# Vision tower with a state-space layer and experts: order of the first loads, and which landed stores GpSimd looks for

### Which function is being tuned?

```
patches = img.reshape(B, 3, 14, 14, 14, 14)...reshape(B, 196, 588)
h = concat([cls, patches @ W.T + b], 1) + pos             # 128 x 197 x 128
h = h + s5(layernorm(h))       # states: a[t] = lambda * a[t-1] + Bbar u[t]; y = 2 Re(C a) + D u
x = layernorm(h)
probs = softmax(x @ w_gating); expert = argmax(probs)     # 6 experts
gate = top1 / (top1 + top2 + eps)
h = h + gate * gelu(layernorm(x) * gamma @ w1[expert]) @ w2[expert]
```

### What does the change do?

SyncE issues the fourth piece of patches ahead of the identity. ScalarE issues the loads of constants and places after its work of step one, and VectorE copies the triangle and the bases at the end of its step two. TensorE makes the small product for the gate ahead of the first embedding. GpSimd looks for landed stores ahead of its first store of a tile, and for those of the tile two before; it has no look in tiles 0 and 1.

```
             load_token(2)
+            load_token(3)
             sp.dma_start(ident, consts[:, C_ID:C_ID + 128]).then_inc(ident_landed, 16)
-            load_token(3)
...
+            setup_gating()
             embed(1, 0)
-            setup_gating()
             setup_operands()
...
             act.dma_start(rhs_s[:, :, E:PROD], c_ph).then_inc(cph_landed, 16)
-            act.dma_start(cst[:, C_TRI:C_PLACE], consts[:, C_TRI:C_PLACE]).then_inc(consts_landed, 16)
-            act.dma_start(cst[:, C_PLACE:C_END], consts[:, C_PLACE:C_END]).then_inc(places_landed, 16)
...
-            for q in range(U):
+            step(1, 0)
+            act.dma_start(cst[:, C_TRI:C_PLACE], consts[:, C_TRI:C_PLACE]).then_inc(consts_landed, 16)
+            act.dma_start(cst[:, C_PLACE:C_END], consts[:, C_PLACE:C_END]).then_inc(places_landed, 16)
+            for q in range(1, U):
                 step(q + 1, q)
...
-            dve.wait_ge(consts_landed, 16)
-            dve.tensor_copy(tri[:], cst[:, C_TRI:C_TRI + 128])
-            dve.tensor_copy(base[:, 0, :], cst[:, C_BASE:C_BASE + E])
...
+                if m == 2:
+                    dve.wait_ge(consts_landed, 16)
+                    dve.tensor_copy(tri[:], cst[:, C_TRI:C_TRI + 128])
+                    dve.tensor_copy(base[:, 0, :], cst[:, C_BASE:C_BASE + E])
...
                 pool.sem_inc(pool_passed, 1)
+                if not (fixed and k < 2):
+                    pool.wait_ge(stored[(v - 2) % V], (g if v < 2 else g + 1) * (16 * TJ))
+                    pool.sem_inc(results_left, 1)
                 for j in range(TJ):
                     if last:
                         pool.wait_ge(last_parts, j + 1)
                     pool.indirect_dma_start(
...
-                    if j == 1 and not (fixed and k == 0):
-                        pool.wait_ge(stored[(v - 1) % V], (g if v < 1 else g + 1) * (16 * TJ))
-                        pool.sem_inc(results_left, 1)
```

### What did one profiled run look like?

How to read it: one execution, slowest core, us unless ns; L and a number is a source line. 1 busy time by engine, 2 the same in 40 slices (tenths; PEclk the granted TensorE clock), 3 DMA queues, 4 the chain that set the end, 5 groups by cost and what they waited for, 6 DMA issues and landing times.

```text
span 840.7 us, 21864 instructions
## 1 busy us (share of the span) xinstructions
PE 809.8 (96%) x6216; PEld 757.5 (90%) x6216; DVE 676.7 (80%) x3001; ACT 472.7 (56%) x1050; POOL 584.9 (70%) x739
## 2 busy tenths in 40 slices
PE   8999999999999999999999899999999999999980
PEld 7999999999999999999999778888888888888870
DVE  6688888888887888888889898888878887888760
ACT  3433543444434433443443587888788878887860
POOL 1377887787878877877887776666566566665576
PEclk9999999999999999999999999999999999999995
DMA  9554454445444554455440778788888888888821
GB/s 264 184 183 147 146 208 167 145 170 183 165 170 146 183 181 153 147 185 185 145 142 29 251 225 308 244 296 299 282 306 299 290 286 284 298 303 301 301 87 34
DMA packets 75597, 174.88 MB, mean 208 GB/s; under 512 B 11378, under 2 KB 50059, under 8 KB 61202
## 3 DMA queue, kind: packets, MB, share of 16 engines
q1 hardware_dynamic: 61438, 147.34, 50.4%
q0 software_dynamic: 12960, 26.26, 9.5%
q10 hardware_dynamic: 1140, 0.65, 0.3%
HBM read 77.91 MB, written 28.84 MB: 127 GB/s over the span
## 4 chain that ended last, share of the span: by engine, by line
PE 86%; issue 4%; POOL 3%; DVE 3%; DMA 3%; ACT 1%; SPq 1%; POOLq 0%; ACTq 0%; DVEq 0%
PE ps_h L528 20%; PE ps_oo L551 6%; PE ps_bu L612 5%; PE ps_h L529 5%; PE ps_oo L554 5%; PE ps_oo L553 5%; PE ps_oo L688 4%; PE ps_oo L685 4%; PE ps_oo L686 4%; PE ps_bu L617 3%; PE ps_ut L587 2%; PE ps_rank L717 2%; PE ps_h L708 2%; POOL out L1651 2%; DMA out<-xm,place_i 2%
## 5 line engine op out<-in xcount | busy, mean ns | idle before, releaser
L1651 POOL DMA_INDIRECT out<-xm,place_i x208 | 202.5, 974 | 123.8 <-DMA out<-xm,place_i 71.3
L1514 POOL DMA_INDIRECT lists<-rows,dest x197 | 197.4, 1002 | 55.1 <-issue 47.5
L824 ACT ACTIVATE u_b<-h_b,nmr,rs 128x128 f32<-128x128 f32 x197 | 81.3, 483 | 247.4 <-DVE nmr L1132 247.4
L528 PE MATMUL ps_h<-wm,xm 128*128 128x128 f32 x1568 | 207.4, 275 | 1.6 <-DMA xm<-x_main 1.4
L528 PEld LDWEIGHTS ps_h<-wm,xm 128*128 128x128 f32 x1568 | 191.1, 192 | 2.1 <-DMA xm<-x_main 1.8
L1498 POOL TENSOR_TENSOR rows<-ve,half_t 128x8 f32<-128x8 f32 (+1 forms) x50 | 82.2, 1644 | 4.2
L1460 DVE TENSOR_TENSOR hidden<-ps_ht,hidden 128x512 fp32r<-128x512 f32 x52 | 35.9, 691 | 56.5 <-ACT ps_ht L906 56.2
L529 PE MATMUL ps_h<-wt,xt 85*128 85x128 f32 x392 | 75.8, 274 | 0.0
L1460 DVE TENSOR_TENSOR hidden<-ps_bu,hidden 128x512 fp32r<-128x512 f32 x104 | 71.3, 686 | 1.3 <-ACT ps_bu L906 0.3
L905 ACT ACTIVATE hidden<-ps_bu 128x512 fp32r<-128x512 f32 x104 | 61.9, 595 | 9.2 <-PE ps_bu L688 6.5
L688 PE MATMUL ps_oo<-hidden,w_t 128*128 128x512 f32 x156 | 62.2, 399 | 0.6 <-DVE hidden L1460 0.6
(11 more groups left out here) (304 smaller groups left out, 2268.4 us busy)
## 6 DMA issues: line engine op xcount, KB each, us to landing
w_t<-w_all SPq DMA_DIRECT2D x65, 1024.0 KB, 5.3
xm<-x_main SPq DMA_DIRECT2D x47, 1024.0 KB
xm<-lists SPq DMA_DIRECT2D x39, 264.0 KB, 5.3
xt<-x_tail SPq DMA_DIRECT2D x49, 160.0 KB
xm<-lists SPq DMA_DIRECT2D x26, 132.0 KB, 3.1
out<-xm,place_i POOLq DMA_INDIRECT x208
lists<-rows,dest POOLq DMA_INDIRECT x197, 3.8
raw<-w SPq DMA_DIRECT2D x12, 256.0 KB, 5.1
```

What stands on the lines that cost most here:

```text
L528: pe.matmul(ps_h[:, rows_t], xm[:, XSLOT[q], c, rows_t], wm[:, c, :], start=(c == 0), stop=False)
L824: last = act.activation(u_b[:, t, :], h_b[:, XSLOT[slot(q, 1)], t, :], ACT.Identity, bias=nmr1[:, t:t + 1], scale=rs1[:, t:t + 1])
L1514: pool.indirect_dma_start(out=lists, out_offset=bass.IndirectOffsetOnAxis(ap=dest[:, qs, t:t + 1], axis=0), in_=rows[:, qs, t, R_H:R_H + L ...
L1651: pool.indirect_dma_start(out=out, out_offset=bass.IndirectOffsetOnAxis(ap=place_i[:, v, j:j + 1], axis=0), in_=res[:, v, j, :], in_offset ...
```

### How fast was the old version?

| what | value |
|---|---|
| median of three runs | 843.27 us |
| profiled execution, its span | 842.55 us, 840.7 us |
| PE, DVE, POOL, ACT busy share | 96%, 80%, 70%, 56% |
| copies of place_i by VectorE (one for each tile) | 52, begun from 488.3 to 815.6 us |
| indirect stores to out by GpSimd | 208, begun from 495.0 to 837.1 us, median 972 ns |
| last row of PE | begun at 817.01 us, 0.66 us |
| constants, places (ScalarE's queue), identity | 140.5 KB, 98.5 KB, 64.0 KB |

### What did the forecast say?

TensorE is busy for 96% of the span, but patch loads set the start and GpSimd's lagging stores the end: 843.27 - 1.0 - 14.9 = 827.4 us. It predicted 828.0 us, range 825.5 to 838.0.

### Faster or slower?

Faster: a run takes 1.7% less time than it did.

| | before | after |
|---|---|---|
| median of four runs each | 843.45 us (842.88 to 843.82) | 829.17 us (828.02 to 829.5) |
| profiled execution, its span | 842.55 us, 840.7 us | 829.04 us, 827.2 us |
| PE and POOL busy share | 96%, 70% | 98%, 71% |
| last row of PE begun | 817.01 us | 816.59 us |
| last store begun, end of the span | 837.06, 840.7 us | 823.54, 827.2 us |

The ratio is 0.9829, with a 95% interval from 0.9812 to 0.9846. Of the 13.5 us between the spans, TensorE's work accounts for 0.42 us (817.01 - 816.59); all the rest lies between the last products and the last store.

The account below looks back on a forecast made before the run.

Parts of the forecast that it names:

- The waits eat the slack, and the lag stays: GpSimd, each tile: stores 5.10 us plus waits 1.37 us make 6.47 against 6.42 us, so its starting lag is never made up.
- Two tiles back removes nearly all waits: GpSimd's look for landed stores: 2.55 us more before each wait, waits at most 3.9 us, so nearly all vanish.
- The rival, landings limited by the shared DMA engines: GpSimd's stores: waits return elsewhere and only part of the lag is recovered, 832 to 840 us; no chance of its own.
- The last store 14.9 us sooner: End of the program: GpSimd issues the last store at about 822.1 instead of 837.06 us.
- the sum of 827.4 us: Whole kernel: 843.27 us before, less 1.0 us at the start and 14.9 us at the end.
- The start gives about 1.0 us: Program start: patches land about 1 us sooner; transposes begin at about 12.0 instead of 12.96 us, bounded by VectorE's operand.
- Stores issued more eagerly delay TensorE's loads: Strongest way to slower: eager stores and constants in the first steps delay loads, lag stays, 846 us; chance of slower 0.03.
- "Faster", with a chance of 0.93: Whole kernel: direction of the time, forecast 828.0 us; chance of same 0.04, of slower 0.03.

### Why was the prediction right, and where it was off?

**Main cause.** The kernel became 14.3 us faster because GpSimd no longer loses time in its look for landed stores, the semaphore wait for stores that it issued a moment ago, and so makes up a lag of about 20 us well before the last tile: 71.3 us of waits became 0.6, and the last store began at 823.54 instead of 837.06. With the new look alone the kernel took 829.97 us (the whole change 829.17); with only the count of tiles looked back changed from one to two, at the old place, 830.35; with only the first loads moved, 842.48. What counts is how many stores GpSimd issues between a store and the look for it:

| place of the look, tiles back | stores between | time, us |
|---|---|---|
| ahead of the first store, one back | 0 | 961.89 |
| after the second store, one back (before) | 2 | 843.45 |
| ahead of the first store, two back (as in the change) | 4 | 829.97 |
| after the second store, two back | 6 | 830.35 |

All four differ in the look alone. In the first, whose trace shows 48 landings, a store landed 2.1 to 7.3 us after its begin. Without pauses two stores between put the look 3.5 us behind that begin (2 x 1.276 + 0.97), past 22 of these 48; four put it 6.1 us behind, past 45. For the other variants, whose landings are not all shown, this is an estimate.

**"The waits eat the slack, and the lag stays": right.** The forecast set 5.10 us of stores and 1.37 us of waits against 6.42 us for a tile. The lag was 20 to 23 us from tile 3 to tile 46. Two runs show that it is kept and not made by the look. With 4.97 us of work added on GpSimd at tile 14 the kernel took 7.7 us longer (850.34 against 842.68): GpSimd was still 5.7 us further behind at the last tile, and TensorE ended 1.6 us later for a cause that was not traced. Letting the lag go first and then looking one tile back from tile 18 on cost nothing (829.83). The 1.37 us is thus not a fixed price of the look. With a lag of 21 or of 27.9 us the waits came to about what the tiles left over (71.3 and 69.0 us); level with VectorE, they were 18.8 us and the rest of the slack went into waiting for results.

**"Two tiles back removes nearly all waits": right.** The forecast set the longest wait of 3.9 us against 2.55 us more between a store and its look. The 71.3 us became 0.6, with some 2 us more where the profile names no releaser. The lag shrank by 1.1 us a tile, near the 6.42 - 5.10 = 1.3 of the forecast, and was gone at about tile 18 of 52. The rival, landings limited by the shared DMA engines, would have left 832 to 840 us. Landings do take longest where these engines are busiest (last section), but four stores between are enough.

**"The last store 14.9 us sooner": too much by 1.8 us; this is the step that was off.** Compared with the row of before it came 13.5 us sooner, 0.4 of them from the start of the program, so 13.1 from the look; by the medians the look alone gave 13.9 (843.83 to 829.97). The forecast let the first store of the last tile begin 0.6 us after VectorE turned to the last results. It began 2.4 us after (819.71 against 817.29), since GpSimd was still issuing tile 50: the places of the last two tiles are copied 3.0 us apart (812.16 and 815.16) and their results begin 5.06 us apart (812.23 and 817.29), less than the four stores of tile 50 need together with the step from results to first store (2.4 us there as well). That is the 1.8 us by which the sum of 827.4 us falls short of 829.17; its other differences nearly cancel (the profiled execution before took 842.55 us and not 843.27, and the start gave 0.42 us between the traces and not 1.0). Behind the last store's begin come 3.66 us to the end of the span, 3.64 before. The Trainium skill, in "DMA: Bandwidth & Descriptors", section "Anatomy of one DMA — SWDGE (gpsimd) path", gives about 2 us of fixed cost for a store issued by GpSimd, most of it the wait for the receipt from the target memory. The shortest landings that the traces show, 2.09 us from a store's begin, agree with it.

**"The start gives about 1.0 us": right in size, not in what limits it.** Two comparisons size it: the first loads moved alone gave 1.35 us (842.48 against 843.83, ratio 0.9985, interval 0.9975 to 0.9995), and adding them to the other look gave 0.8 (829.97 to 829.17). The forecast took the wait for the fourth piece of patches away and let VectorE's operand be the next limit. The wait, 0.96 us in the trace before, is gone, but it was not a fixed price: with the same old loads it was 1.44 us with the new look alone, 0.21 with the lag let go first, and none in the executions where TensorE began slowly. And VectorE's operand, ready at 12.03 us, did not become the limit: in the profiled execution of the kernel after, the transposes began at 13.54 because TensorE was late, step two's embedding began 0.43 us sooner, and the last product of the program 0.42. That is the rate of TensorE in that execution, told in the last section.

**"Stores issued more eagerly delay TensorE's loads": did not happen.** From 560 to 800 us PE is busy in all 40 us of each 40 us stretch, before and after, and VectorE's copies of places for tiles 14 and 50 lie 233.84 and 233.83 us apart.

**"Faster", with a chance of 0.93: right in direction.** The time fell clearly, with an interval of the ratio from 0.9812 to 0.9846. But the fall is 1.7%, and the forecast of 828.0 us was itself 1.8% below 843.27; counted as a change of 2% or more, neither is one.

### What carries over to other kernels?

When an engine issues stores and must learn that old ones have landed, let it ask for stores that lie further back than a landing takes under load (up to 7.3 us here), as far as free slots allow: one number in a semaphore wait was worth 1.6% here. An engine with slack in every step should make up a late start by itself; if its lag is the same after forty steps, look for a wait that grows into the slack. Read the end of the timeline first: a busy share of 96% hid 23 us in which TensorE had stopped (817.67 to 840.7).

### What did the runs show of the hardware?

TensorE's first microseconds differ between executions of the same instructions. The 12 filling products ahead of the first patches, unchanged code, took 1.61 us in the kernel before, 1.60 with the changed look alone and 2.93 with two tiles back at the old place, three kernels with the same start. Of six executions with the old loads three took about 1.6 us and three 2.93; both with the moved loads took 2.93. These are the rows of the first and the third:

```profile
4.96 1.61 PE L478 MATMUL ps_bu<-zeros 128*128 128x128 f32 x12
```

```profile
5.23 2.93 PE L478 MATMUL ps_bu<-zeros 128*128 128x128 f32 x12
7.95 1.91 PE L528 MATMUL ps_h<-wm,xm 128*128 128x128 f32 x8
...
10.08 1.52 PE L528 MATMUL ps_h<-wm,xm 128*128 128x128 f32 x8
...
12.77 1.06 PE L528 MATMUL ps_h<-wm,xm 128*128 128x128 f32 x8
14.03 0.64 PE L494 MATMUL ps_oo<-cst,states 128*128 128x128 f32 x4
```

Each of these executions had run the same 12 products from about 1.65 us on, in 2.93 us, and the class token at 4.50; then the faster of the two rates came at about 5 us in one and between 10 and 11.5 us in the other, where the eight products of the second embedding take 1.52 us, between 1.91 and 1.06. The durations, 2.93 against 1.61 us, would fit the lower and the higher of the two levels, 1.2 and 2.4 GHz. But the granted clock of the windows view is 1.00 for 5.00 to 6.50 us in both kinds, so here the products' own durations tell more than that column. The Trainium skill, in "TensorE: Matmul & The Clock Gate", Part 1, says that the number of slow products at a kernel's start varies from run to run of the same kernel. These traces, of kernels with the same start, agree. Together with the wait for the fourth piece of patches, this moves the transposes of the start between 11.86 and 14.03 us in kernels with the old loads, more than the moved loads gain, so a gain of this size is to be read from the times and not from one pair of traces.

Indirect stores land late while the DMA engines are busy with loads. With one tile back ahead of the first store, the last stores of tiles 3 to 50 landed 2.09 to 7.29 us after their begin. The landings of less than 3 us fell in stretches in which the mean busy share of the 16 DMA engines was 0.53 or less, for example 2.26 us at a share of 0.39. Those of 3.6 us and more fell, but for one, in stretches with 0.66 to full, for example 7.14 us at 0.98, the landing of the store begun at 693.80; SyncE had begun to issue two loads of 1 MB of weights at 692.80.

Last, 4.97 us of added work shifted the lag by 6.9 us, about one tile (6.42). The three lags at which GpSimd settled, 2.3, 21.0 and 27.9 us, lie about three tiles and one tile apart. That the lag settles in steps of a tile would fit landings that follow the rhythm of the tiles' loads. Free slots did not hold it: with the lag of 27.9 us VectorE waited for one only once, 0.3 us. No run here tries another length of work, and what ties the waits to just the slack stays open.
